# Four joined edits to a fused attention and mixture-of-experts layer: paired gathers, value bias on GpSimd, routing inside the heads, a buffer cleared by GpSimd

**Profile.** How to read it: one execution, slowest core, us unless ns; L and a number is a source line. 1 busy time by engine, 2 the same in 40 slices (tenths; PEclk the granted TensorE clock), 3 DMA queues, 4 the chain that set the end, 5 groups by cost and what they waited for, 6 DMA issues and landing times.

```text
span 1877.9 us, 31076 instructions
## 1 busy us (share of the span) xinstructions
PE 1829.2 (97%) x10033; PEld 1538.5 (82%) x10034; DVE 1468.5 (78%) x2793; ACT 1156.8 (62%) x2477; POOL 720.2 (38%) x548
## 2 busy tenths in 40 slices
PE   5999999999999999999999999999998999999998
PEld 3688888878888888888888888888887888888886
DVE  7887788478888888888878887888886666767887
ACT  2345555177777777777777777777775777772221
POOL 1057722432210621212522106212126666666886
PEclk9999999999999999999999999999999999999999
DMA  6243333321223122133112221221325998987852
GB/s 249 96 130 121 120 123 107 123 75 33 68 63 81 38 61 59 35 74 74 51 34 68 63 70 50 57 62 35 102 59 182 308 310 303 311 273 271 305 182 83
DMA packets 139252, 230.42 MB, mean 123 GB/s; under 512 B 29951, under 2 KB 71039, under 8 KB 132612
## 3 DMA queue, kind: packets, MB, share of 16 engines
q1 hardware_dynamic: 113504, 170.91, 29.1%
q10 hardware_dynamic: 10788, 32.87, 5.3%
q0 software_dynamic: 14848, 25.26, 4.5%
HBM read 174.23 MB, written 67.31 MB: 129 GB/s over the span
## 4 chain that ended last, share of the span: by engine, by line
PE 82%; issue 5%; POOL 5%; DMA 3%; ACT 2%; DVE 2%; POOLq 0%; ACTq 0%; SPq 0%; DVEq 0%
PE banks L77 14%; PE banks L79 14%; PE banks L78 14%; PE banks L1072 12%; PE banks L1049 7%; PE banks L1051 7%; PE banks L1050 6%; POOL chosen L1481 5%; PE banks L1360 4%; PE banks L1362 2%; DMA dn_raw<-in_wdn 1%; DMA rows_raw<-xn_rows,index 1%; PE banks L1139 1%; ACT prob L933 0%; DMA rows_raw<-in_wv 0%
## 5 line engine op out<-in xcount | busy, mean ns | idle before, releaser
L947 ACT ACTIVATE pt_hi<-banks 128x512 fp32r<-128x512 f32 (+3 forms) x640 | 343.1, 536 | 259.9 <-PE banks L1072 258.0
L1007 DVE TENSOR_TENSOR pt_lo<-banks,pt_hi 128x512 fp32r<-128x512 f32 (+3 forms) x640 | 389.0, 608 | 97.5 <-ACT pt_hi L947 89.0
L933 ACT ACTIVATE prob<-banks,row_min 128x512 f32<-128x512 f32 (+3 forms) x640 | 398.7, 623 | 16.2 <-DVE row_min L1000 12.9
L1072 PE MATMUL banks<-cst,prob 128*128 128x128 f32 x2176 | 342.7, 273 | 1.2 <-DVE pt_lo L1007 1.1
L1072 PEld LDWEIGHTS banks<-cst,prob 128*128 128x128 f32 x2176 | 269.2, 140 | 61.3 <-DVE pt_lo L1007 6.9
L837 POOL TENSOR_TENSOR left<-pair_raw,cst 128x512 fp32r<-128x512 f32 x64 | 83.6, 1306 | 586.0 <-PE banks L1051 387.9
L77 PE MATMUL banks<-pt_hi,bands 128*128 128x512 f32 (+3 forms) x640 | 284.8, 445 | 0.5
L983 DVE TENSOR_REDUCE chunk_min<-banks 128x1 f32<-128x512 f32 (+1 forms) x384 | 250.6, 653 | 33.8 <-PE banks L1051 23.2
L1049 PE MATMUL banks<-right,left 128*128 128x512 f32 (+3 forms) x640 | 238.3, 372 | 7.8 <-ACT prob L933 7.5
L79 PE MATMUL banks<-pt_hi,bands 128*128 128x512 f32 (+3 forms) x640 | 233.8, 365 | 0.0
L78 PE MATMUL banks<-pt_lo,bands 128*128 128x512 f32 (+3 forms) x640 | 233.6, 365 | 0.0
(11 more groups left out here) (214 smaller groups left out, 3866.0 us busy)
## 6 DMA issues: line engine op xcount, KB each, us to landing
pair_raw<-in_wgu SPq DMA_DIRECT2D x32, 1024.0 KB, 7.6
qk_heads<-t SPq DMA_DIRECT2D x80, 256.0 KB, 2.5
pair_raw<-qk_heads SPq DMA_DIRECT2D x80, 256.0 KB, 5.0
inv_cols<-inverse_sums SPq DMA_DIRECT2D x64, 256.0 KB, 4.1
o_heads<-head_out SPq DMA_DIRECT2D x64, 256.0 KB, 3.0
pair_raw<-o_heads SPq DMA_DIRECT2D x16, 1024.0 KB
dn_raw<-in_wdn ACTq DMA_DIRECT2D x30, 512.0 KB, 5.6
expert_rows<-rows_out ACTq DMA_DIRECT2D x32, 384.0 KB, 4.0
```

Of the source, the lines that this page charges most:

```text
L933: nc.scalar.activation(prob[:, at:at + w], p_s[:, m % SRING, 0:w], ACT.Exp, bias=row_min[:, row % NRING:row % NRING + 1], scale=-1.0, accu ...
L947: nc.scalar.activation(pt_hi[:, m % PRING, x:TG], p_t[:, m % TRING, x:TG], ACT.Copy)\
L1007: v.tensor_tensor(pt_lo[:, m % PRING, x:TG], p_t[:, m % TRING, x:TG], pt_hi[:, m % PRING, x:TG].bitcast(F32), ALU.subtract).then_inc(pt_re ...
L1072: last = nc.tensor.transpose(p_t[:, m % TRING, i * P:(i + 1) * P], prob[:, at:at + P], ident)
```

**Starting point.**

- time, median of 3: 1876.29 us (1874.85 to 1878.03)
- profiled execution: 1880.14 us, span 1877.9 us
- mean granted TensorE clock: 0.996
- TensorE busy: 1829.2 us (97%)
- VectorE / ScalarE / GpSimd busy: 78% / 62% / 38%

**Computes.**

```python
xn = layernorm(x)
q, k, v = xn @ Wq + bq, xn @ Wk + bk, xn @ Wv + bv
s = softmax(causal(rope(q) @ rope(k).T / sqrt(16))) @ v
s = s @ Wo + bo
scores = sqrt(softplus(xn @ gate_w.T))
idx = top_k(scores + bias, 6)
w = 1.5 * scores[idx] / sum(scores[idx])
pos = running count of each expert;  valid = pos < 192
xb[expert, pos] = xn;  inter = silu(xb @ w_gate.T) * (xb @ w_up.T)
yb = inter @ w_down.T
routed = sum_k(yb[expert_k, pos_k] * where(valid, w_k, 0))
shared = clip(silu(xn @ sg.T) * (xn @ su.T), -10, 10) @ sd.T
out = x + s * silu(routed + shared)
```

**Patch.**

1. The value bias is no longer a 17th-row product: its preparation on GpSimd and one matmul for each of 16 tiles fall away; the bias is loaded to all partitions, and GpSimd adds it to the raw values in attention before it splits them (16 additions of 128x512; GpSimd's loop over key heads is unrolled). Both bias loads move from ScalarE's queue to SyncE's, behind the first weights.
2. The routing weights and slots, 24 VectorE operations before the heads, go into the first twelve heads: one slot column in each of heads 0 to 5, one weight column in each of heads 6 to 11, and three operations more (the slot bases) into head 0. The scatter waits for the sixth head.
3. GpSimd issues the gathers of experts 2 and 3 together before its expert loop.
4. GpSimd clears the first buffer of the last stage, VectorE only the second.

```diff
@@ GpSimd, front
-            bias_rows(bv, top_row, bv_parts)
             pool.wait_ge(tok_loaded, 16)
             pool.wait_ge(table_cleared, 16)
             pool.wait_ge(route_ready, 1)
...
@@ VectorE, front and heads
-            for k in range(K):
+            def weight_of(k):
                 link(v.tensor_tensor(rc, hot(k), score, ALU.mult))
                 link(v.tensor_reduce(wk[:, k, :], rc, AX.X, ALU.add))
 
-            dve.wait_ge(pos_ready, 1)
-            link(v.tensor_scalar(rb, p_pos, float(CAP), FAR, ALU.is_ge, ALU.mult))
-            link(v.tensor_tensor(rb, p_pos, rb, ALU.add))
-            link(v.tensor_tensor(rb, rb, cst[:, C_BASE:C_BASE + E].unsqueeze(1).to_broadcast([P, NT, E]), ALU.add))
-            for k in range(K):
+            def slot_bases():
+                dve.wait_ge(pos_ready, 1)
+                link(v.tensor_scalar(rb, p_pos, float(CAP), FAR, ALU.is_ge, ALU.mult))
+                link(v.tensor_tensor(rb, p_pos, rb, ALU.add))
+                link(v.tensor_tensor(rb, rb, cst[:, C_BASE:C_BASE + E].unsqueeze(1).to_broadcast([P, NT, E]), ALU.add))
+
+            def slot_of(k):
                 link(v.tensor_tensor(rc, hot(k), rb, ALU.mult))
                 link(v.tensor_reduce(dk[:, k, :], rc, AX.X, ALU.add))
-            v.tensor_copy(scat[:, :, :], dk[:, :, :]).then_inc(route_ready, 1)
...
-            def head(n, b, scale, more):
+            def head(n, b, scale, more, slot=None, share=None):
                 for u in range(NG):
...
                     if u == 1 and more:
                         weight_lo(1 - b, n + 2)
+                    if slot == 0 and u == 0:
+                        slot_bases()
+                    if slot is not None and u == 2:
+                        slot_of(slot)
+                    if share is not None and u == 2:
+                        weight_of(share)
                 rotate(n, NG - 1, scale)
             dve.wait_ge(rope_loaded, 16)
-            with dve.Fori(0, HEADS // 2) as i:
+            for n in range(K):
+                head(n, n % 2, QSCALE, True, slot=n)
+            v.tensor_copy(scat[:, :, :], dk[:, :, :]).then_inc(route_ready, 1)
+            for n in range(K, 2 * K):
+                head(n, n % 2, QSCALE, True, share=n - K)
+            with dve.Fori(K, HEADS // 2) as i:
...
@@ TensorE, values
-                    three_passes(nc, out, xt_hi[:, c, a], xt_lo[:, c, a], wv_hi[:, c, :], wv_lo[:, c, :], c == 0, False)
-                if t == 0:
-                    pe.wait_ge(parts_ready, 1)
-                    pe.wait_ge(one_ready, 1)
-                nc.tensor.matmul(out, one_r[:, :], bv_parts[:, :], start=False, stop=True).then_inc(v_psum, 1)
+                    last = three_passes(nc, out, xt_hi[:, c, a], xt_lo[:, c, a], wv_hi[:, c, :], wv_lo[:, c, :], c == 0, c == NC - 1)
+                last.then_inc(v_psum, 1)
...
@@ GpSimd, attention
-        with pool.Fori(0, KV) as j:
+        pool.wait_ge(early["value_bias_loaded"], 16)
+        for j in range(KV):
...
+                raw = v_raw[:, 4 * r:4 * r + 4, :]
+                bias = keep["value_bias"][:, j * HD:(j + 1) * HD].unsqueeze(1).to_broadcast([P, 4, HD])
+                nc.gpsimd.tensor_tensor(raw, raw, bias, ALU.add).then_inc(biased, 1)
+                pool.wait_ge(biased, NG * j + r + 1)
...
@@ GpSimd, experts
+        def gather(e):
+            pool.wait_ge(x_psum, e - 1 + CR)
+            for h in range(2):
+                at = 2 * e + h
+                pool.indirect_dma_start(rows[:, e % 2, h, :], None, d["xn"],
+                                        bass.IndirectOffsetOnAxis(ap=index[:, at:at + 1], axis=0),
+                                        bounds_check=T - 1, oob_is_err=False).then_inc(gathered[e % 2], 16)
+
+        gather(2)
+        gather(3)
         for e in range(E):
             b = e % 2
-            if e + 2 < E:
-
-                pool.wait_ge(x_psum, e + 1 + CR)
...
+            if 2 <= e < E - 2:
+                gather(e + 2)
...
@@ GpSimd, last stage
-        pool.wait_ge(cleared, 2)
+        pool.wait_ge(mlp["dn_ready"], E + CR)
+        pool.wait_ge(mlp["gu_done"], E - 1 + CR)
+        pool.memset(chosen[:, 0, :, :], 0.0).then_inc(first_cleared, 1)
+        pool.wait_ge(first_cleared, 1)
+        pool.wait_ge(cleared, 1)
...
@@ VectorE, last stage
+        for b in range(2):
+            next_slots(b, b)
         rest_of_heads(0, 0)
         dve.wait_ge(mlp["dn_ready"], E + CR)
-        for b in range(2):
-            v.memset(chosen[:, b, :, :], 0.0).then_inc(cleared, 1)
-            next_slots(b, b)
+        v.memset(chosen[:, 1, :, :], 0.0).then_inc(cleared, 1)
         rest_of_heads(1, 1)
```

More of the change, by code:

```diff
@@ L95, in project @@
         inter_hi, inter_lo = sb("inter_hi", [P, 2, NI, TG], F32R), sb("inter_lo", [P, 2, NI, TG], F32R)
-        bv, top_row, bv_parts = t2[0:2, 0, :], t2[0:2, 1, :], sb("bv_parts", [2, C], F32R)
-        one_r = sb("one_r", [2, P], F32R)
-        gw = t2[:, 2, 0:NC * E].rearrange("p (c e) -> p c e", e=E)
+        gw = sb("gw", [P, NC, E])
         gw_hi, gw_lo = sb("gw_hi", [P, NC, E], F32R), sb("gw_lo", [P, NC, E], F32R)
@@ L131, in project @@
         x_loaded = [sem(f"x_loaded{q}") for q in range(NG)]
-        x_half_loaded, gw_loaded, bias_chain = sem("x_half_loaded"), sem("gw_loaded"), sem("bias_chain")
-        gw_ready, one_ready, bias_loaded = sem("gw_ready"), sem("one_ready"), sem("bias_loaded")
+        x_half_loaded, gw_loaded = sem("x_half_loaded"), sem("gw_loaded")
+        gw_ready, bias_loaded, value_bias_loaded = sem("gw_ready"), sem("bias_loaded"), sem("value_bias_loaded")
         const_loaded, small_loaded, wv_loaded, rope_loaded, tok_loaded = (
@@ L136, in project @@
         var_ready, sd_ready, xn_ready, xn_stored = (sem(n) for n in ("var_ready", "sd_ready", "xn_ready", "xn_stored"))
-        chain, parts_ready = sem("chain"), sem("parts_ready")
+        chain = sem("chain")
         wv_hi_ready, wv_ready = sem("wv_hi_ready"), sem("wv_ready")
@@ L179, in _ @@
                 sp.dma_start(w_raw[:, b, :], ins["wqk"][b]).then_inc(w_loaded[b], 16)
+            sp.dma_start(keep["value_bias"][:, :], ins["bv"].rearrange("a c -> (a c)").partition_broadcast(P)).then_inc(value_bias_loaded, 16)
+            sp.dma_start(keep["bias_row"][:, :], ins["bo"].rearrange("a c -> (a c)").partition_broadcast(P)).then_inc(bias_loaded, 16)
             for q in range(NG):
@@ L267, in _ @@
             act.dma_start(gw[:, :, :], ins["gate_w"]).then_inc(gw_loaded, 16)
-            act.dma_start(bv[:, :], ins["bv"].rearrange("a c -> (a c)").partition_broadcast(2)).then_inc(small_loaded, 16)
-            act.dma_start(keep["bias_row"][:, :], ins["bo"].rearrange("a c -> (a c)").partition_broadcast(P)).then_inc(bias_loaded, 16)
             act.dma_start(ebias[:, :], ins["ebias"].partition_broadcast(P)).then_inc(small_loaded, 16)
@@ L420, in _ @@
                     v.tensor_tensor(gw_lo[:, :, :], gw[:, :, :], gw_hi[:, :, :].bitcast(F32), ALU.subtract).then_inc(gw_ready, 1)
-                    dve.wait_ge(const_loaded, 16)
-                    v.tensor_copy(one_r[:, :], cst[0:2, C_ONES:C_ONES + P]).then_inc(one_ready, 1)
                     dve.wait_ge(x_loaded[1], 16)
@@ L426, in _ @@
                     link(last)
+            dve.wait_ge(const_loaded, 16)
             v.tensor_copy(ones_b[:, :], cst[:, C_ONES:C_ONES + P])
@@ L452, in _ @@
             score = ra
-            dve.wait_ge(small_loaded, 32)
+            dve.wait_ge(small_loaded, 16)
             link(v.tensor_tensor(rb, score, ebias[:, :].unsqueeze(1).to_broadcast([P, NT, E]), ALU.add))
@@ L642, in project @@
     return {"turned": rot_ready, "row_stored": row_stored, "scattered": scattered, "xn_stored": xn_stored, "wv_ready": wv_ready,
-            "shared_ready": shared_ready, "down_psum": down_psum, "down_evicted": down_evicted, "bias_loaded": bias_loaded}
+            "shared_ready": shared_ready, "down_psum": down_psum, "down_evicted": down_evicted, "bias_loaded": bias_loaded, "value_bias_loaded": value_bias_loaded}
 def attention_parts(nc, keep):
@@ L695, in attend @@
     v_loaded = [sem(f"v_loaded{r}") for r in range(NG)]
-    split_hi = sem("split_hi")
+    split_hi, biased = sem("split_hi"), sem("biased")
     q_split, k_split, v_split = sem("q_split"), sem("k_split"), sem("v_split")
@@ L1425, in combine @@
         m[n] for n in ("o_loaded", "shared_loaded", "x_loaded", "chosen_loaded", "written"))
+    first_cleared = keep["semaphore"]("first_cleared")
     weight_ready, slot_ready, turned, cleared, o_hi_ready, o_ready, s_done, mix_chain, gate_ready, end_chain, result_ready = (
@@ L1585, in build @@
                 "index": sb("index", [HALF, 2 * E], U32)}
-        keep["bias_row"] = sb("bias_row", [P, C])
+        keep["bias_row"], keep["value_bias"] = sb("bias_row", [P, C]), sb("value_bias", [P, C])
         keep |= {"pair_raw": sb("pair_raw", [P, 2, NG * TG]), "rows_raw": sb("rows_raw", [P, NT * HD]),
```

**Effect.** Run time stayed within half a per cent, up by 0.41%.

| | before | after |
|---|---|---|
| time, median of 6 runs each | 1877.82 us (1874.85 to 1881.49) | 1886.15 us (1884.62 to 1890.71) |
| span of the profiled execution | 1877.9 us | 1885.5 us |

The ratio is 1.0041, 95% interval 1.0028 to 1.0055: slower by 0.41%.

What follows compares the result with a forecast made beforehand. The prediction took TensorE as the limit in the projection front and the heads, with no slack in the heads' weight loop. It summed 1876.3 - 8 + 17 - 4 = 1881 us, range 1866 to 1890.

Steps and rivals of the forecast that it cites:

- The bias matmuls are worth 8 us of TensorE time: Projection front: taking 16 bias matmuls of 0.497 us out of the value rows saves 8 us; GpSimd's additions in attention count nothing.
- Twelve heads grow by 1.4 us each: First twelve query and key heads: two more VectorE operations before the fourth quarter delay the weight load, together +17 us.
- The strongest way to be wrong: Heads: they swallow the routing because the weight loop regains slack, kernel 1864 us; no own chance, faster in all 0.24.
- One gather issued earlier saves 4 us in the experts: Experts: TensorE no longer waits 2.6 us for one late gather; with the slower matmuls that followed, 4 us saved.
- The clearing is worth nothing: Last stage: its clearing lies before its gathers can start, so the edit counts nothing.

**Why the prediction was right.**

The main cause of the slower time is the place of the routing in the heads. Each of twelve heads got two VectorE operations of 0.69 us between its third and its fourth quarter. The load of later weights waits for the fourth quarter, and the next head but one waits for those weights, which ScalarE rounds to a high part and VectorE subtracts to a low part. So the mean head went from 10.88 to 12.27 us, all twelve together took 16.5 us more, and TensorE, which had not waited for the low parts at all, waited 12.0 us for them in eleven pieces. The heads as a whole took 238.3 us instead of 218.2, more than the two real gains of the change, 8.9 us in the front and 3.8 in the experts.

- **The bias matmuls are worth 8 us of TensorE time.** Right: the front ends 8.9 us earlier, and each of the sixteen had cost 0.52 us (0.75 us from the matmul before it to the one behind it, where 0.23 is usual), 8.3 us in all. With the additions on GpSimd, attention takes 1040.3 us against 1040.4: the 22 us of work fall into GpSimd's waits. No run had this edit alone.
- **Twelve heads grow by 1.4 us each, because the weight loop has no slack; +17 us.** The mechanism was right: 1.4 us a head, 16.5 us over the twelve. With only the six weight columns in the heads, at the same place, and the slots ahead of them, the heads took 225.6 us; with those six columns moved a few lines on, behind the last rotation, 218.5 us, and the kernel 1866.72 us instead of 1873.48. It is not the amount of work: the same operations, in the same heads, cost nothing at the other place.
- **What the term of the heads lacked:** 4 us at their end. The slot columns were made over six heads, so the scatter of 96 transfers, 130 us of GpSimd, ended at 300.9 instead of 238 us. GpSimd's next work, the splits of the shared expert's weights into high and low parts, had been spaced by the heads; now it ran back to back beside VectorE, whose operations went from 0.68 us to as much as 2.06. A low part came late, TensorE waited 2.4 us for it, and from 307.8 to 311.2 us its granted clock was 0.50. With the routing behind the rotation and this meeting of the two engines left in, the kernel took 1875.21 us; with half of the scatter left out besides, so that the splits were spaced again, 1868.18 us. The prediction gave the scatter's new time no term, and no reason why not. These 4 us, and a sum that starts at 1876.3 us where six runs give 1877.82, make up the 5 us by which the sum came out too low.
- **The strongest way to be wrong: the loop regains slack once VectorE starts the heads on time.** It does not: the weights of the third head already came 2.55 us after ScalarE was ready for them, and those of the next ones 3.2 to 3.9 us. With the routing alone put back ahead of the heads the kernel took 1879.44 us, no gain over the kernel before (1878.97 us beside it): VectorE then comes late, TensorE waits 6.73 us and its granted clock is 0.50 for the next 3.5 us. So a move of the routing is needed if the bias matmuls are to pay, and only its place was wrong.
- **One gather issued earlier saves 4 us in the experts.** Right in size: 268.1 to 264.3 us in the two profiles, and with the gathers alone put back the kernel took 1891.62 us instead of 1886.15. Since this stage varied by some 5 us from one kernel to another with the same gathers, the size is less certain than those of the other terms.
- **The clearing is worth nothing.** GpSimd's clearing took 2.66 us in a wait for the last expert rows of which 9.95 us were still left; the last stage took 185.2 us against 184.9. No run had this edit alone either.

**What to carry to other kernels.**

Mean idle time of an engine does not say where work can be put: follow the loop of prefetch (what lets the load start, what waits for it), and put extra work behind the instruction that lets the load start, not ahead of it. When a producer is moved later, look at what its consumer runs into at the new time, not only at whether it still ends in time. And a saving on the busiest engine can be lost whole where another engine then reaches the next stage later than it.

**What the runs showed of the hardware that was not expected.**

- In the changed kernel from 300.8 to 310.9 us, VectorE operations beside GpSimd's splits grew only if both of their inputs lie in SBUF: the rotation, the product of the swapped halves with a table, and the low weight part went from 0.68 or 0.69 to between 1.11 and 2.06 us, while the product that reads PSUM and another table stayed at 0.74 us. The Trainium skill, "SBUF — State Buffer", section "SBUF: two separate sides", says that VectorE and GpSimd share one pair of ports as an exclusive lock, which concerns, among others, VectorE operations with two SBUF inputs while GpSimd reads SBUF. On which operations grow, this trace agrees; the splits grew too, from 1.30 us to as much as 1.73, and which engine held the other up each time is not worked out here. Single splits already did this before: the product of the swapped halves took 1.18 us beside one at 302.0 us in the kernel before, where VectorE had the time. GpSimd's scatter, issued all the time beside the heads, did not lengthen them: the same product took 0.68 us at 153 us without it and at 293 us with it.
- A wait of TensorE can be paid twice. With the routing put back ahead of the heads, 6.73 us without work were followed by a granted clock of 0.50, the level of 1.2 GHz and not 2.4, from 110.5 to 114.0 us. In the changed kernel the wait of 2.40 us was followed by 1.5 us of matmuls at 0.39 to 0.49 us and then, from 307.8 to 311.2 us, by matmuls of 0.63 us at a granted clock of 0.50. The eleven waits of 0.8 to 1.5 us in the heads before that were not: from 100 to 250 us the granted clock was 1.00.
- A matmul over two rows (the bias) cost more TensorE time than a full one: 0.52 us each, 8.3 us for the sixteen, where a full one follows the next after 0.23 us.
